# Value products over four key tiles, single-bank maxima scores, and the output bias as two matmul rows

**Trace summary.** The page is one execution under the profiler, slowest core; times in us unless marked ns, Lnnn a source line. Parts: engine busy times, 40 slices in busy tenths (PEclk is TensorE's granted clock), DMA queues, the critical chain, the costliest instruction groups (busy, mean ns, idle before and its releaser), DMA issues.

```text
span 680.2 us, 15460 instructions; the slowest of 8 cores (676.2 to 680.2 us)
## 1 busy us (share of the span) xinstructions
PE 633.7 (93%) x4680; PEld 404.3 (59%) x4680; DVE 498.6 (73%) x689; ACT 374.7 (55%) x702; POOL 528.9 (78%) x311
## 2 busy tenths in 40 slices
PE   0689999989999999999999999999999999998975
PEld 0267777678866656665656656656656656455642
DVE  3887777638987677778787787787877777466685
ACT  2554333421257667666676676666766767755122
POOL 1966778835599999999999999898898998911345
PEclk9999999989999999999999999999999999998995
DMA  8910225373852230320312303303113000000012
GB/s 239 297 55 1 94 94 171 135 217 96 249 127 57 60 72 10 80 67 15 72 36 52 72 10 79 70 11 76 42 42 72 10 10 3 9 9 9 1 47 79
DMA packets 24336, 50.11 MB, mean 74 GB/s; under 512 B 4960, under 2 KB 7520, under 8 KB 22816
## 3 DMA queue, kind: packets, MB, share of 16 engines
q1 hardware_dynamic: 24256, 49.11, 26.1%
HBM read 31.79 MB, written 14.68 MB: 68 GB/s over the span
## 4 chain that ended last, share of the span: by engine, by line
PE 85%; issue 5%; DVE 4%; ACT 2%; DMA 2%; POOL 1%; SPq 1%; DVEq 0%; POOLq 0%; ACTq 0%
PE banks L964 21%; PE banks L972 19%; PE banks L177 16%; PE p_ps_unit L643 14%; PE banks L980 6%; DMA x<-in_x 2%; PE banks L997 2%; PE banks L1172 1%; PE p_ps_ffn_then_scores L122 1%; PE p_ps_yT_then_scores L669 1%; PE banks L122 1%; DVE p_x_normed L84 1%; PE p_ps_xqT L177 1%; ACT p_exponentials L904 1%; PE p_ps_xqT L107 1%
## 5 line engine op out<-in xcount | busy, mean ns | idle before, releaser
L904 ACT ACTIVATE p_exponentials<-banks 128x512 f32<-128x512 f32 x512 | 277.4, 596 | 129.2 <-PE banks L964 128.5
L220 DVE TENSOR_REDUCE maxima<-banks 128x1 f32<-128x1024 f32 x234 | 275.8, 1216 | 89.7 <-PE banks L177 89.7
L940 POOL TENSOR_TENSOR p_exp_sums<-p_exp_sums,p_exponentials 128x1024 f32<-128x1024 f32 x120 | 283.2, 2386 | 0.9 <-ACT p_exponentials L904 0.2
L972 PE MATMUL banks<-p_exponentials,v 128*32 128x256 f32 x2048 | 137.7, 387 | 0.0
L972 PEld LDWEIGHTS banks<-p_exponentials,v 128*32 128x32 f32 x2048 | 53.7, 109 | 68.4 <-issue 46.4
L964 PE MATMUL banks<-p_q_rows,p_k_rows 98*128 98x512 f32 x256 | 87.7, 424 | 1.9 <-ACT p_exponentials L904 1.9
L940 POOL TENSOR_TENSOR p_exp_sums<-p_exponentials 128x1024 f32<-128x1024 f32 x30 | 70.8, 2381 | 21.5 <-ACT p_exponentials L904 21.5
L964 PE MATMUL banks<-rows_of_head 98*128 98x512 f32 x256 | 86.8, 420 | 0.4 <-ACT p_exponentials L904 0.4
L177 PE MATMUL banks<-p_k_rows,p_q_rows 96*128 96x512 f32 x256 | 69.9, 394 | 0.0
L964 PEld LDWEIGHTS banks<-p_q_rows,p_k_rows 98*128 98x128 f32 x256 | 43.5, 189 | 35.8 <-issue 30.6
L964 PEld LDWEIGHTS banks<-rows_of_head 98*128 98x128 f32 x256 | 43.4, 188 | 31.7 <-issue 26.3
(11 more groups left out here) (133 smaller groups left out, 826.1 us busy)
## 6 DMA issues: line engine op xcount, KB each, us to landing
p_k_rows<-scratch_k SPq DMA_DIRECT2D x24, 256.0 KB, 4.4
rows_of_head<-scratch_k SPq DMA_DIRECT2D x21, 256.0 KB, 4.7
scratch_k<-p_rotated_hi SPq DMA_DIRECT2D x8, 512.0 KB, 2.9
scratch_k<-p_rotated_then_lo SPq DMA_DIRECT2D x8, 512.0 KB, 4.1
p_cos_sin_cos<-in_rope SPq DMA_DIRECT2D x4, 768.0 KB, 10.8
rows_of_head<-scratch_q SPq DMA_DIRECT2D x24, 128.0 KB, 4.9
p_q_rows<-scratch_q SPq DMA_DIRECT2D x24, 128.0 KB, 4.7
x<-in_x SPq DMA_DIRECT2D x8, 256.0 KB, 12.1
```

The costliest lines, as they stand in the source:

```text
L220: dve.tensor_reduce(mx[:, h % 2, r // 2, r % 2:r % 2 + 1], scores, AX.XY, ALU.max).then_inc(used, 1)
L904: act.activation(ex[:, kt % RING, c * 512:(c + 1) * 512], p_b[:, half % E_BANKS, :], ACT.Exp, scale=SCALE).then_inc(exp_done, 1)
L940: pool.tensor_tensor(dst, first, ex[:, k % RING, :], ALU.add).then_inc(added, 1)
L972: mm = pe.matmul(p_o[c * HD:(c + 1) * HD, :], v_all[:, kt, h * HD:(h + 1) * HD], ex[:, kt % RING, c * QC:(c + 1) * QC], start=(kt == 0), s ...
```

**Old kernel.**

- median of the timed runs: 681.04 us (680.59 to 681.83)
- profiled execution, slowest core: 680.2 us
- TensorE busy: 633.7 us, 93%
- VectorE busy: 498.6 us, 73%
- ScalarE busy: 374.7 us, 55%
- GpSimd busy: 528.9 us, 78%
- share of TensorE in the chain that ended last: 85%

**Reference program.**

```python
def _L0_attn_ref(x, Wq, bq, Wk, bk, Wv, bv, Wo, bo):          # x: (4, 2048, 512), H = 16, HD = 32
    q = (x @ Wq.T + bq).reshape(b, l, H, HD).transpose(0, 2, 1, 3)
    k = (x @ Wk.T + bk).reshape(b, l, H, HD).transpose(0, 2, 1, 3)
    v = (x @ Wv.T + bv).reshape(b, l, H, HD).transpose(0, 2, 1, 3)
    q, k = _apply_rope(q, cos, sin), _apply_rope(k, cos, sin)
    scores = jnp.einsum('bhsd,bhed->bhse', q, k) * scale
    attn = jax.nn.softmax(scores, axis=-1)
    out = jnp.einsum('bhse,bhed->bhsd', attn, v)
    out = out.transpose(0, 2, 1, 3).reshape(b, l, e)
    return out @ Wo.T + bo
def _L0_ffn_ref(x, weight_q, weight_scale, bias):
    amax = jnp.max(jnp.abs(x2d), axis=-1, keepdims=True)
    x_scale = jnp.maximum(amax, EPS) / 127.0
    x_q = jnp.clip(jnp.round(x2d / x_scale), -128, 127).astype(jnp.int8)
    return x_q @ weight_q.T * x_scale * weight_scale + bias
x = x + 0.5 * ffn(layernorm(x))
x = x + attn(layernorm(x))
x = x + 0.5 * ffn(layernorm(x))
```

**Change tried.** TensorE works in steps of four key tiles. In a step eight exponent scores and eight maxima scores alternate, the last two of each in pairs, and then come the value products of the four tiles before. Each maxima score has one bank of 512 keys of its own, one reduction of VectorE, and a ring of four banks. Copies, reciprocals and sums move to fitting places in the steps. The output bias is split into a high and a low part, which are put by DMA into rows 96 and 97 of the last block of the output weight, against two rows of ones; the additions on GpSimd in the heads are gone. The number of matmuls over keys, values and ones is the same.

```diff
@@ -141,6 +141,14 @@
 AHEAD = 6
+CHUNKS_PER_TILE = SEQ // 512
+CHUNKS_PER_HEAD = NQ * CHUNKS_PER_TILE
+FIRST_CHUNKS = 2 * (SLOTS + AHEAD)
+def maxima_until(n):
+    return n // 2 + 1 if n < FIRST_CHUNKS else FIRST_CHUNKS // 2 + n - FIRST_CHUNKS + 1
 MAXIMA_SIGNALS = ("a_done", "a_used", "nm_done", "m_split", "m_turn", "m_row")
...
@@ -217,7 +225,8 @@
 def maximum(dve, h, r, scores, mx, used):
-    dve.tensor_reduce(mx[:, h % 2, r // 2, r % 2:r % 2 + 1], scores, AX.XY, ALU.max).then_inc(used, 1)
+    dve.tensor_reduce(mx[:, h % 2, r // 2, 2 * (r % 2):2 * (r % 2) + 2], scores, AX.X, ALU.max).then_inc(used, 1)
 
...
@@ -564,6 +573,9 @@
         act.activation(wo_hi[:], wo_raw[:], ACT.Copy).then_inc(wo_hi_done, 1)
+        act.wait_ge(bo_loaded, 16)
+        act.wait_ge(y_done, N1)
+        act.activation(keep["bo_hi"].bitcast(F32R), bo, ACT.Copy).then_inc(keep["bo_split"], 1)
 
...
@@ -608,6 +620,9 @@
         pool.wait_ge(wo_split, 1)
+        pool.wait_ge(keep["bo_split"], 1)
+        pool.tensor_tensor(bo.bitcast(F32R), bo, keep["bo_hi"], ALU.subtract).then_inc(keep["bo_split"], 1)
+        pool.wait_ge(keep["bo_split"], 2)
 
...
@@ -674,6 +689,7 @@
 LAST_ROWS = E - HD - (KC - 1) * P
+BIAS_ROWS = 2
 
...
@@ -685,7 +701,8 @@
     if "last block" in kinds:
-        terms += [(o[0:LAST_ROWS, KC - 1, tokens], w[0:LAST_ROWS, KC - 1, :]) for o, w in parts]
+        rows = (LAST_ROWS + BIAS_ROWS, LAST_ROWS, LAST_ROWS)
+        terms += [(o[0:n, KC - 1, tokens], w[0:n, KC - 1, :]) for n, (o, w) in zip(rows, parts)]
     if "last head" in kinds:
...
@@ -707,7 +724,9 @@
 
-    PAIRS = NT // 2
+    GROUP = 4
+    GROUPS = NT // GROUP
+    IN_STEP = "mememememememmee"
     EVEN = [0, 2, 4, 6, 8, 10]
...
@@ -715,10 +734,10 @@
     POOL_ADDS = sorted([(k, 0) for k in EVEN[1:]] + [(k, 1) for k in ODD[1:]])
-    MAX_PAIR = (NT - AHEAD) // 2 - 1
-    TURN_PAIR, NORMALISE_ADD, SPLIT_ADD = MAX_PAIR + 1, 3, 5
-    TILE_SUM_PAIR, SUM_PAIR, COPY_PAIR = 1, 2, 3
-    INVERT_AFTER, INVERT_LAST_AFTER = (3, 4), (8, 10)
+    LAST_OF_NEXT = CHUNKS_PER_HEAD - 2 * AHEAD - 1
+    TURN_AFTER, NORMALISE_ADD, SPLIT_ADD = LAST_OF_NEXT + 6, 3, 4
+    RAW_TILE, COPY_TILE = GROUP, 2 * GROUP
+    INVERT_AFTER, INVERT_LAST_AFTER = (7, 9), (10, 12)
     PIECES = len(INVERT_AFTER)
...
+    p_a, p_b = banks[:, 0:4, :], banks[:, 4:4 + E_BANKS, :]
...
-    LOW_PARTS_AT = {3: (0,), 4: (1,), 5: (2,), 6: (3,), 7: (4, 5)}
+    LOW_PARTS_AT = {7: (0,), 9: (1,), 11: (2,), 13: (3,), 15: (4, 5)}
...
+    FIRST_TERM_STEP = 1
+    PLACES = IN_STEP.count("m")
+    TERMS_PER_STEP = BESIDE // (GROUPS - FIRST_TERM_STEP)
...
@@ -774,10 +794,10 @@
 
-    def slot_of(h, kt):
-
-        ahead = SLOTS * (h + 1) + kt + AHEAD
-        return divmod(ahead, SLOTS) if ahead < SLOTS * H else None
+    def chunk_ahead(h, i):
+        n = CHUNKS_PER_HEAD * (h + 1) + 2 * AHEAD + i
+        return n if n < CHUNKS_PER_HEAD * H else None
 
...
@@ -808,13 +828,21 @@
                 load_max_rows(h + 1)
+            if h == 1:
+                sp.wait_ge(wo_last_loaded, 16 * 2 * 4)
+                sp.wait_ge(bo_split, 2)
+                for n, part in enumerate((bo_hi, bo)):
+                    sp.dma_start(wo_hi[LAST_ROWS + n:LAST_ROWS + n + 1, KC - 1, :].bitcast(F32),
+                                 part[0:1, :]).then_inc(bo_rows_loaded, 16)
         store(H - 2)
...
     def vector(dve):
-        def next_maximum(h, r):
-            dve.wait_ge(a_done, SLOTS * h + r + 1)
-            maximum(dve, h, r, p_a[:, r % 2], mx, a_used)
+        def next_maximum(n):
+            h, r, c = n // CHUNKS_PER_HEAD, n % CHUNKS_PER_HEAD // CHUNKS_PER_TILE, n % CHUNKS_PER_TILE
+            dve.wait_ge(a_done, maxima_until(n))
+            dve.tensor_reduce(mx[:, h % 2, r, c:c + 1], p_a[:, n % 4, :], AX.X, ALU.max).then_inc(a_used, 1)
 
...
@@ -839,26 +867,30 @@
 
-        for h in range(H):
-            for j in range(PAIRS):
-                for kt in (2 * j, 2 * j + 1):
-                    if slot_of(h, kt):
-                        next_maximum(*slot_of(h, kt))
-                    if h > 1 and kt in INVERT_AFTER:
-                        invert_piece(h - 2, INVERT_AFTER.index(kt))
-                    if h == H - 1 and kt in INVERT_LAST_AFTER:
-                        invert_piece(h - 1, INVERT_LAST_AFTER.index(kt))
-                if j == MAX_PAIR and h + 1 < H:
-                    dve.wait_ge(a_used, SLOTS * (h + 2))
+        for h in range(H - 1):
+            if h == 3:
+                dve.wait_ge(bo_rows_loaded, 16 * BIAS_ROWS)
+                dve.memset(o_hi[LAST_ROWS:LAST_ROWS + BIAS_ROWS, KC - 1, :].bitcast(F32), 1.0).then_inc(bo_ones, 1)
+            for i in range(CHUNKS_PER_HEAD):
+                if chunk_ahead(h, i) is not None:
+                    next_maximum(chunk_ahead(h, i))
+                if h > 1 and i in INVERT_AFTER:
+                    invert_piece(h - 2, INVERT_AFTER.index(i))
+                if i == LAST_OF_NEXT:
+                    dve.wait_ge(a_used, maxima_until(CHUNKS_PER_HEAD * (h + 2) - 1))
                     minus_maximum(dve, h + 1, nm, mx, nm_done)
-                if j == TURN_PAIR and h + 1 < H:
+                if i == TURN_AFTER:
                     turn_minus_maximum(dve, h + 1, m_parts, m_turned, m_split, m_turn, m_row)
-                if h == H - 1:
-                    for kt in (2 * j, 2 * j + 1):
-                        if kt in LAST_ADDS:
-                            add_tile(kt)
-                    for n in LOW_PARTS_AT.get(j, ()):
-                        low_part(n)
+        h = H - 1
+        for kt in range(NT):
+            if kt in (3, 4):
+                invert_piece(h - 2, kt - 3)
+            if kt in INVERT_LAST_AFTER:
+                invert_piece(h - 1, INVERT_LAST_AFTER.index(kt))
+            if kt in LAST_ADDS:
+                add_tile(kt)
+            for n in LOW_PARTS_AT.get(kt, ()):
+                low_part(n)
 
...
@@ -882,13 +914,15 @@
                 for c in range(2):
-                    if kt == 2 and c == 0 and h > 0:
+                    if kt == RAW_TILE and c == 0 and h > 0:
                         wait(act, o_norm, h - 2)
                         act.wait_ge(pv_done, NT * h)
+                        act.wait_ge(tile_summed, len(PE_TILES) * h)
                         act.activation(o_raw[:, (h - 1) % 2], p_o, ACT.Copy).then_inc(o_raw_done, 1)
-                    if kt == 2 * COPY_PAIR and c == 0 and h > 0:
+                    if kt == COPY_TILE and c == 0 and h > 0:
                         wait(act, inverted, PIECES * (h - 1))
                         act.wait_ge(den_done, h)
+                        act.wait_ge(pv_done, NT * h + GROUP)
                         act.activation(den[:], p_d, ACT.Copy).then_inc(den_copied, 1)
...
@@ -923,11 +957,6 @@
         for h in range(H - 1):
-            if h == 1:
-                pool.wait_ge(bo_loaded, 16)
-            if 1 <= h <= N3:
-                x1 = x1_all[:, h - 1, :]
-                pool.tensor_tensor(x1, x1, bo[:], ALU.add).then_inc(x1o_done, 1)
             for n, (k, odd) in enumerate(POOL_ADDS):
...
@@ -949,12 +978,14 @@
     def tensor(pe):
-        def next_max_scores(h, r):
+        def next_max_scores(n):
+            h, r, c = n // CHUNKS_PER_HEAD, n % CHUNKS_PER_HEAD // CHUNKS_PER_TILE, n % CHUNKS_PER_TILE
             u = h % U
-            if r == 0 and h >= FIRST:
+            if n % CHUNKS_PER_HEAD == 0 and h >= FIRST:
                 pe.wait_ge(qk_loaded[u], 16 * N_LOADS * (h // U + (u >= FIRST)))
-            wait(pe, a_used, SLOTS * h + r - 1)
-            max_scores(pe, r, p_a[:, r % 2], qa[u], ka[u], a_done)
+            pe.wait_ge(a_used, maxima_until(n - 4))
+            pe.matmul(p_a[:, n % 4, :], qa[u][0:ROWS, r * P:(r + 1) * P], ka[u][0:ROWS, c * 512:(c + 1) * 512],
+                      start=True, stop=True).then_inc(a_done, 1)
 
...
@@ -965,8 +996,6 @@
         def times_v(h, kt):
-            if kt == 0:
-                wait(pe, o_raw_done, h)
             pe.wait_ge(exp_done, 2 * (NT * h + kt + 1))
...
@@ -984,7 +1013,7 @@
             if g == 0 and i == 0:
-                pe.wait_ge(a_used, SLOTS * H)
+                pe.wait_ge(a_used, maxima_until(CHUNKS_PER_HEAD * H - 1))
                 pe.wait_ge(wo_split, 1)
...
@@ -996,15 +1025,15 @@
 
-        def values_of_pair(n):
-
-            for tile in (2 * n, 2 * n + 1):
+        def values_of_group(n):
+            for tile in range(GROUP * n, GROUP * (n + 1)):
                 times_v(*divmod(tile, NT))
...
             for kt in PE_TILES:
-                sum_over_keys(ex[:, kt % RING, :]).then_inc(tile_summed, 1)
+                sum_over_keys(ex[:, kt % RING, :], start=(kt == PE_TILES[0])).then_inc(tile_summed, 1)
 
...
@@ -1026,33 +1055,38 @@
                 pe.wait_ge(k_ones, FIRST if h == 0 else U)
-            for j in range(PAIRS):
-                for c in range(2):
-                    exp_scores(h, 2 * j, c)
-                for kt in (2 * j, 2 * j + 1):
```

(63 more changed lines are left out.)

**Estimate beforehand.** TensorE was taken to bound the attention stage. Blocks of four were to save 22 us over fifteen heads and the last head perhaps 1: 681 - 23 + 2, about 660 us; predicted 661, 8 times in 10 between 651 and 672.

**After the run.** The edit cost 0.86% of the run time.

The changed kernel is slower: 686.84 us, the median of five comparable runs (684.27 to 690.66), against 681.0 us. The ratio is 1.0086 with a 95% interval of 1.0064 to 1.0108. Much longer executions (712.85 us of the kernel before, 725.95 us of the changed one, 723.03 us in the last experiment) are left out of the medians and ratios. The profiled execution took 684.74 us, its slowest cores 682.8 and 682.9 us.

A forecast was written before the change was run, and what follows sets the result against it.

The forecast's parts named there:

- The gain by the blocks of four: TensorE in the attention heads: 5.75 us a step, 0.37 less; about 1.5 us a head, 22 us over fifteen heads.
- the test of VectorE by its load over a head: Attention heads: VectorE's reductions (21.8 us) and two reciprocals total about 24.2 us, under a new head of 25.6.
- The other way named: Heads: VectorE's reductions and semaphore waits exceed 27.1 us, TensorE waits for freed banks, kernel near 685 us; slower had 0.07.
- ScalarE and its three banks: Alternating scores: ScalarE, 1.09 us for two exponentials, is slower and catches up in the value block; 0.1 us a step, 6 us.
- a gain of 1 us: The last head: the change adds perhaps 1 us of gain there.
- The output bias off GpSimd: Heads: GpSimd loses the 1.277 us bias addition that eight heads carry and at 25.6 us just fits.
- The 1 us allowed for splitting the bias at the start: Start of the kernel: splitting the output bias may cost 1 us; its rows cost nothing at the end.

The follow-up runs named there:

- the last experiment: Changed kernel, order untouched, each reduction in the heads' stage reading 256 of 512 scores, exponentials of a quarter of the scaled score: 669.9 us, 0.9833 of the kernel before.

**Why the prediction was wrong.**

The prediction was 661 us, between 651 and 672, a gain of 20 us; the change made the kernel slower by 0.86%, about 6 us.

**The main cause.** A head has four steps. In each, TensorE makes eight exponent scores and eight maxima scores, the latter into a ring of four banks that VectorE reduces, and then a block of value products. In every ordinary head TensorE waits about 1.5 us for banks of maxima scores that VectorE hasn't reduced yet. With VectorE's reciprocals moved out of the second step's reductions and the scores strictly alternating, nothing else changed, a head takes 25.9 us instead of 27.4, and the kernel 0.9796 of the kernel before instead of 1.0086 of it. With the order untouched and the reductions cut from 679 to 420 ns (each reads half of its bank), a head takes 25.8 us as well. A head of the kernel before takes 27.03 us: the waits, 1.5 us, cost more than the 1.2 us that the change gives.

**There are two waits, each worth about half.** A 0.94 us reciprocal stands among the reductions of the second step, and its scores take 4.90 us instead of 3.96; moving the reciprocals alone gave 11 us. And in each step the eighth maxima score stands where the fourth one's bank has only just been reduced; letting it stand one score later gave 9 us.

**The gain by the blocks of four was there, a little smaller than forecast.** The prediction gave 0.37 us a step of four key tiles: value products 1.86 us instead of 2.00, the sixteen scores 3.9 us instead of 4.12. Value products took 1.86 us exactly. The scores take 3.96 us where nothing disturbs them, since one costs 0.235 us, not 0.2325. So a step saves 0.30 us and a head 1.2 us, not 1.5: 4 x (3.96 + 1.86) + 2.6 = 25.9 us, which is what the kernel with both changes of order shows. The Trainium skill, in "TensorEngine Tiling (Array Packing)", section "Key Properties", says that a change of tiling mode drains TensorE. The trace agrees as far as it goes: the first score behind a block of value products costs 0.43 us and every further one 0.235, and halving the number of blocks halves that.

**The step that failed is the test of VectorE by its load over a head.** The prediction put 24.2 us of reductions and reciprocals against a head of 25.6 us and concluded that VectorE takes little back. Its own terms, 21.8 us of reductions and two reciprocals of 0.943, add up to 23.7, and even that is too high: back to back a reduction costs 0.61 us, not 0.68, and VectorE is 79% busy in the changed kernel. But TensorE stops on one bank at one moment. In a step TensorE wants its eighth bank after some 3.3 us (0.43 + 12 x 0.235), and VectorE, which begins 0.54 us into the step, needs 4.9 us for eight (8 reductions took 4.88 us); the ring of four holds the difference only if nothing else stands in VectorE's queue there. In the 1.9 to 3.6 us of a value block VectorE gets no new bank and falls idle (2.06 us before the second step), and this idle time is what made its load look harmless.

**The other way named was the right place with the wrong condition.** The prediction said that the kernel ends near 685 us if VectorE takes over 27.1 us a head and TensorE waits for freed banks. The time, 686.84 us, is near it and the wait is this one, but it came with VectorE at 79%. The condition was a total, and a slower kernel had a chance of 0.07.

**ScalarE and its three banks** were given 0.1 us a step, 6 us in all. In ordinary heads nothing of it is seen: in the kernel with both changes of order TensorE is busy 279.91 of 280 us. In the steps without maxima scores, near the end, TensorE does go at ScalarE's pace. There the changed kernel's chain goes from an exponential to a score and on to the next, 0.47 us for each score instead of 0.235:

```profile
592.25 0.61 ACT p_exponentials L938
...
593.00 0.47 PE banks L995
...
593.48 0.47 PE banks L995
```

The kernel before waits for ScalarE in the same place: by its chain on core 6 the eight scores of four key tiles take 2 x 1.74 = 3.48 us there, against 3.89 and 3.70 us in two such steps of the changed kernel. So the loss is 0.2 to 0.4 us a step, less the 0.14 us that its value products gain.

From the last turn (the transpose of a head's maxima by VectorE) to the output's last block the changed kernel needs 45.0 us, the kernel before 42.5, where the prediction had a gain of 1 us. Little of this is ScalarE's. The last turn comes 24.2 us behind the one before it, against 25.9, so the two stretches together are 69.2 us against 68.4. And in the last stretch TensorE's granted clock was 0.96 on all four cores looked at, against 1.00 on three of the four in the kernel before, where the fourth, at 0.96, took 43.7 us instead of 42.1. In the kernel with both changes of order the same stretch took 43.5 us on two cores at 1.00 and 46.7 us on two at 0.93. This is read from the traces; no run tried it.

With both changes of order the kernel took 668.0 us, not 661. About 4 us of the difference is the head of 25.9 us in place of 25.6, fifteen times; the rest lies in the stretches at both ends. One is the second head, where the turns are 29.4 us apart on cores 3 and 6, against 26.4 in the kernel before: ScalarE waits there for GpSimd's sums to free a tile, and TensorE for ScalarE. The clock has a part in it: on these two cores it was 0.94 from 208 to 238 us, while cores 1 and 4, at 1.00, took 26.8 and 27.4 us. The chain of core 6 of this kernel, in that head:

```profile
214.58 2.39 POOL p_exp_sums L969
...
216.99 0.02 ACTq L935
...
217.11 0.61 ACT p_exponentials L938
```

**The output bias off GpSimd** was counted as relief for GpSimd, and the kernel before shows that it frees nothing on the path: its head takes 27.02 us with the addition of 1.28 us (early heads, 291.07 to 318.09 us) and 27.02 us without it, as the timeline of VectorE in late heads has it:

```profile
480.35 0.20 DVE L207 STREAM_TRANSPOSE minus_max_parts_turned<-minus_max_parts 128x32 f32<-128x32 f32 x1
507.37 0.20 DVE L207 STREAM_TRANSPOSE minus_max_parts_turned<-minus_max_parts 128x32 f32<-128x32 f32 x1
```

The 1 us allowed for splitting the bias at the start isn't seen either: the first turn comes at 183.0 us, against 183.7.

**What stays open.** The timed runs differ by 5.9 us, the profiled executions by 2.7 us in their slowest core and 3.8 us in the median core. In three of the five timed runs of the changed kernel the slowest core was one at a lower granted clock (688.8 us at 0.961 in the longest, where cores at 0.988 in the other runs took 680 to 683 us). Whether the new order brings such cores about, or the lower clock near the end, wasn't tried. Nor is it known why the stretch behind the output's last block is 2.1 us shorter, 47.7 us against 49.8.

**What to carry to other kernels.**

An engine that frees buffers for the limiting one is tested step by step, not by its total: write down when each buffer is filled, when it is reduced, and when it is wanted again. When the limiting engine's order is put into larger blocks, its helpers get longer bursts and longer gaps, and everything that stands in a helper's queue (here a 0.94 us reciprocal) belongs in the gaps. Before a reordering is given up because it brought nothing, look for the first piece of the chain that belongs to another engine: here two constants turned a loss of 0.9% into a gain of 2.0%.

**What was not expected of the hardware.**

- Strict alternation of two kinds of matmuls with different weights costs TensorE next to nothing: 0.235 us a matmul of 512 columns against 0.2325 in a row of one kind.
- A matmul that waits for a bank pays more than the wait. In the changed kernel, behind the reduction that ended at 306.86 us, came 0.14 us of issue, and the released score took 0.47 us in the chain instead of 0.24.
- On core 6 the granted clock was 0.51 in 595 to 598 us of the changed kernel, near the lower of the two levels, 1.2 GHz, after 5 us in which TensorE had gone at ScalarE's pace and was busy 4.54 us at full clock; a block of value products took 3.28 us there instead of 1.86. In 598 to 603 us it was 0.95 again. The rows (TensorE, weight loads, VectorE, ScalarE, GpSimd, clock):

```profile
590.00:595.00 5.00, 4.54 (x40) 2.09 (x32) 0.21 (x1) 3.46 (x8) 5.00 (x3) 1.00 0.01 2
595.00:598.00 3.00, 3.00 (x25) 1.30 (x29) 0.00 (x0) 1.31 (x3) 3.00 (x2) 0.51 0.03 8
```
